# A GRU and an RK4 network on one core: which queue issues the first loads, and in what order

### Which function is being tuned?

```python
# layer 0, a GRU cell, scanned over t
gi = x_t @ W_ih + b_ih;  gh = h @ W_hh + b_hh          # 256 -> 768
r = sigmoid(i_r + h_r);  z = sigmoid(i_z + h_z)
n = tanh(i_n + r * h_n)
h = (1 - z) * n + z * h
x = x + h                                              # the drive of layer 1
# layer 1, four RK4 stages for each t
dq = q - q**3 / 3 - p + drive + tanh(q) @ coupling.T + bias
dp = EPSILON * (q + ALPHA - BETA * p)
out_t = drive_t + q_next                               # q, p clipped to +-20
```

### Which lines change?

SyncE no longer issues `x` (the first three time steps) and the second halves of both weights; ScalarE issues these three at the head of its program, ahead of its first activation. On SyncE the first halves of both weights stand right behind the state, and the biases and `fbias` stand behind them; `coup` and the rest of `x` follow as before. Nothing else is changed.

```diff
@@ block.sync
             sp.dma_start(h[:, :], cond_in).then_inc(ld_state, 16)
-            sp.dma_start(x[:, 0 : XFIRST * W], x_in[:, 0:XFIRST, :].rearrange("p t w -> p (t w)")).then_inc(ld_x0, 16)
-
+            sp.dma_start(wih[:, 0, :], wih_in[:, 0, :]).then_inc(ld_wih[0], 16)
+            sp.dma_start(whh[:, 0, :], whh_in[:, 0, :]).then_inc(ld_whh[0], 16)
             sp.wait_ge(brow_zero, 1)
             sp.dma_start(brow[0:P:32, :], biases_in).then_inc(ld_b, 16)
-            sp.dma_start(wih[:, 0, :], wih_in[:, 0, :]).then_inc(ld_wih[0], 16)
             sp.dma_start(fbias[:, :], fbias_in).then_inc(ld_fb, 16)
-            sp.dma_start(wih[:, 1, :], wih_in[:, 1, :]).then_inc(ld_wih[1], 16)
-            for k in range(2):
-                sp.dma_start(whh[:, k, :], whh_in[:, k, :]).then_inc(ld_whh[k], 16)
             sp.dma_start(coup[:, :, :], coup_in).then_inc(ld_coup, 16)
             sp.dma_start(x[:, XFIRST * W :], x_in[:, XFIRST:, :].rearrange("p t w -> p (t w)")).then_inc(ld_x, 16)
@@ block.scalar
+            act.dma_start(x[:, 0 : XFIRST * W], x_in[:, 0:XFIRST, :].rearrange("p t w -> p (t w)")).then_inc(ld_x0, 16)
+            act.dma_start(wih[:, 1, :], wih_in[:, 1, :]).then_inc(ld_wih[1], 16)
+            act.dma_start(whh[:, 1, :], whh_in[:, 1, :]).then_inc(ld_whh[1], 16)
             act.wait_ge(picks, 1)
             act.activation(tr[:, 0:B], pick_both[:, :], ACT.Tanh).then_inc(tables, 1)
```

### Where does the old version spend its time?

How to read it: one execution, slowest core, us unless ns; L and a number is a source line. 1 busy time by engine, 2 the same in 40 slices (tenths; PEclk the granted TensorE clock), 3 DMA queues, 4 the chain that set the end, 5 groups by cost and what they waited for, 6 DMA issues and landing times.

```text
span 185.5 us, 11313 instructions
## 1 busy us (share of the span) xinstructions
PE 153.4 (83%) x4228; PEld 129.5 (70%) x4228; DVE 171.4 (92%) x911; ACT 139.7 (75%) x776; POOL 127.1 (69%) x422
## 2 busy tenths in 40 slices
PE   0179889989998898998999999899889998989752
PEld 0178778777777787777787877777778777778631
DVE  2699999999999999999999999999999999999994
ACT  6577777777878777778888777787877777877851
POOL 5637777667777776677777666877777667777650
PEclk9999968585557967557555555855675558585765
DMA  3950000000000000000000000000000000000000
GB/s 91 317 227 4 10 9 7 12 11 11 12 12 10 4 12 12 9 11 12 11 11 4 14 12 11 11 12 11 9 5 11 12 11 12 12 11 11 5 7 14
DMA packets 5965, 4.69 MB, mean 25 GB/s; under 512 B 5012, under 2 KB 5140, under 8 KB 5912
## 3 DMA queue, kind: packets, MB, share of 16 engines
q1 hardware_dynamic: 5912, 3.98, 7.4%
HBM read 2.93 MB, written 1.05 MB: 21 GB/s over the span
## 4 chain that ended last, share of the span: by engine, by line
PE 47%; DVE 37%; issue 9%; DMA 3%; ACT 2%; SPq 1%
PE ps_c_other L311 20%; DVE ps_c_other L567 10%; PE ps_c_first L311 9%; PE ps_r L311 5%; DVE cub L567 5%; DVE q L567 5%; DVE base L567 5%; PE ps_h L311 5%; PE ps_i L311 3%; DVE rh L567 3%; DVE t L577 3%; DVE npre L567 3%; DMA whh<-whh_dram 3%; PE ps_unread L385 2%; DVE pacc L567 2%
## 5 line engine op out<-in xcount | busy, mean ns | idle before, releaser
L311 PE MATMUL ps_c_other<-t,cp 128*128 128x32 bf16 (+1 forms) x1152 | 54.7, 186 | 16.4 <-DVE ps_c_other L567 11.2
L311 PEld LDWEIGHTS ps_c_other<-t,cp 128*128 128x128 f16 x1152 | 42.5, 103 | 36.7 <-DVE ps_c_other L567 33.0
L463 ACT ACTIVATE t<-q 128x64 f32<-128x64 f32 x97 | 24.8, 256 | 20.9 <-DVE q L567 20.6
L276 POOL TENSOR_TENSOR base<-sp,sdrive 128x64 f32<-128x64 f32 x64 | 19.2, 322 | 22.5 <-ACT sp L451 22.5
L467 ACT ACTIVATE sq<-q 128x64 f32<-128x64 f32 x128 | 31.2, 244 | 3.9 <-DVE q L570 1.4
L567 DVE SCALAR_TENSOR_TENSOR cub<-sq,q 128x64 f32<-128x64 f32 x128 | 32.1, 251 | 1.6
L567 DVE SCALAR_TENSOR_TENSOR base<-q,base 128x64 f32<-128x64 f32 x128 | 32.3, 253 | 0.0
L577 DVE TENSOR_TENSOR t<-t 128x64 f16<-128x64 f32 x128 | 31.6, 247 | 0.1
L567 DVE SCALAR_TENSOR_TENSOR ps_c_other<-q,base 128x64 f32<-128x64 f32 x96 | 30.8, 320 | 0.1
L311 PE MATMUL ps_r<-xhl,wih 128*128 128x32 f16 x384 | 15.5, 187 | 8.6 <-DVE wih L567 8.5
L385 PE MATMUL ps_unread<-wih 128*128 128x128 f16 x128 | 21.7, 266 | 0.0
(11 more groups left out here) (89 smaller groups left out, 427.8 us busy)
## 6 DMA issues: line engine op xcount, KB each, us to landing
out_dram<-outb SPq DMA_DIRECT2D x32, 32.0 KB, 1.5
x<-x_dram SPq DMA_DIRECT2D x1, 928.0 KB, 7.8
wih<-wih_dram SPq DMA_DIRECT2D x2, 384.0 KB, 3.6
whh<-whh_dram SPq DMA_DIRECT2D x2, 384.0 KB, 5.4
coup<-coup_dram SPq DMA_DIRECT2D x1, 256.0 KB, 6.0
x<-x_dram SPq DMA_DIRECT2D x1, 96.0 KB, 2.2
h<-cond_dram SPq DMA_DIRECT2D x1, 32.0 KB, 1.8
brow<-biases_dram SPq DMA_DIRECT2D x1, 12.0 KB
```

The costliest lines, as they stand in the source:

```text
L276: pool.tensor_tensor(base[s][0][:, :], sp0[s][:, :], sdrive[:, :], ALU.add).then_inc(base_ready[s][0], 1)
L311: return pe.matmul(ps[:, half * B : (half + 1) * B], w[:, k, tile * P : (tile + 1) * P], mov, start=start, stop=True, skip_group_check=True)
L463: act.activation(t[:, :], point[:, :], ACT.Tanh).then_inc(t_ready[s], 1)
```

### What were the times without the change?

| what | value |
|---|---|
| time, median of 3 runs | 187.98 us (187.63 to 187.99) |
| profiled execution, its own time | 187.34 us |
| its span in the profile | 185.5 us |
| PE, PEld busy | 153.4 us (83%), 129.5 us (70%) |
| DVE, ACT, POOL busy | 171.4 us (92%), 139.7 us (75%), 127.1 us (69%) |
| DMA share of the chain that ended last | 3% |
| DMA queue of the loads and stores (q1) | 5912 packets, 3.98 MB |

### What was predicted before the run?

The prologue's end, which every later body waits for, was taken to follow the first `wih` cast's start through a nearly gapless VectorE. Sum: 187.98 + 3.0 - 0.2 + 0.4, about 191.1 us; range 189.0 to 192.6 us.

### Faster or slower?

Change in run time: +1.4%.

| | before | after |
|---|---|---|
| time, median of 4 runs | 187.91 us (187.63 to 187.99) | 190.47 us (190.40 to 190.63) |
| profiled execution: its time, its span | 187.34 us, 185.5 us | 190.40 us, 188.6 us |
| biases cast (`bsp`) starts on ScalarE | 3.92 us | 7.42 us |
| first `wih` cast starts on ScalarE | 5.63 us | 8.17 us |
| low parts of `whh` end on VectorE | 11.69 us | 14.92 us |

The changed kernel is slower by 2.56 us: the ratio is 1.0137, with a 95% interval of 1.0116 to 1.0158. In the two profiled executions all of the difference, 3.1 us, arises before the first coupling matmul; the rest takes the same time in both. The timed runs differ by less than these two because the profiled execution of before was 0.57 us quicker than its median.

What follows compares the result with a forecast made beforehand.

Steps and rivals of the forecast that it cites:

- The biases do not overtake, and land near 7.8 us: Prologue, SyncE's queue: the biases wait behind 768 KB of weights, about 240 KB/us per earlier weight halves, landing near 7.8 us.
- The first `wih` cast starts 3.0 us later: Prologue, ScalarE: after the 0.8 us cast of the biases, the first weight cast starts at 8.6 instead of 5.63 us.
- VectorE loses its idle 0.23 us and nothing more is won from earlier weights: Prologue, VectorE between `wih` and `whh` low parts: all weights have landed, so its idle 0.23 us is saved, no more.
- GpSimd beside VectorE costs 0.4 us: Prologue: GpSimd's work on the biases moves beside VectorE's low parts of the weights, adding 0.4 us.
- The sum, 3.2 us: Whole kernel, through the prologue: plus 3.0, minus 0.2, plus 0.4 us on 187.98 us, about 191.1 us.
- The rival, biases that overtake or land by 5 us: Prologue: ScalarE casts `wih` without waiting, earlier weights save about a microsecond, 187.0 us; chance of faster 0.10.

### Why was the prediction right?

The main cause is the late landing of the biases. They are 12 KB, and behind 768 KB of weights they landed at about 7.4 us instead of 3.7 us, while ScalarE's program has their cast ahead of every weight cast and GpSimd makes their low part, which TensorE waits for. The changed kernel took 190.47 us against 187.91 us. With the order alone changed, and SyncE still issuing everything, the kernel took 189.91 us against 187.71 us: 2.2 us of loss without a second queue. With the changed loads, but ScalarE casting `wih` before the biases and GpSimd's low part of them nearly left out, the kernel took 187.89 us against 187.78 us (ratio 0.9978 to 1.0013). So neither ScalarE's issuing ahead of its own work nor the second queue as such left a measurable loss there. The second queue does have a part in the late landing: with the biases put back ahead of all weights on SyncE's queue, and ScalarE's queue as changed, they landed at 5.6 us. How much of the lateness is due to the order and how much to the second queue, when both are changed, is not separated.

Point by point:

- **The biases do not overtake, and land near 7.8 us.** Right: 7.4 us. The prediction took the first from `fbias`, which had landed just behind the weight half in front of it. Its working came out so near by luck, because two of its sizes were off in opposite ways. It counted 240 KB/us, and from 2.4 to 7.4 us the DMA engines moved 1.70 MB, about 340 KB/us. It allowed ScalarE's queue up to the same again as SyncE's, which at its own rate is 6.7 us and a landing near 9.1 us, and chose 7.8 us, which leaves that queue some 500 KB; in fact the two queues moved nearly the same, 0.89 and 0.81 MB. The Trainium skill, page "DMA: Bandwidth & Descriptors", section "Issuing engines are not separate DMA queues", says that transfers of all issuing engines run on the same 16 DMA engines and interleave. The traces agree: with the biases behind one weight half instead of two they still came at 6.8 us, when a half of the other queue landed too.
- **The first `wih` cast starts 3.0 us later.** The step is right and somewhat too large: 2.54 us. The landing came 0.4 us earlier than estimated, and the next cast starts 0.75 us after the bias cast began, not 0.83 us.
- **VectorE loses its idle 0.23 us and nothing more is won from earlier weights.** Right for this order. All weights had landed by 7.8 us, before ScalarE cast the first of them.
- **GpSimd beside VectorE costs 0.4 us.** This is the term that was mis-sized. The `wih` low parts took 9.03 to 12.30 us, 3.27 us instead of 2.73 us, and the five of `whh` 2.69 us instead of 2.23 us: 1.0 us together. Of this, 0.2 us is no slowing at all but VectorE's wait for ScalarE's second `wih` cast. GpSimd's two-input operation on the biases had slowed VectorE before the change already: it overlapped the first `wih` instruction for 1.05 us, and that one took 1.86 us. Now it overlaps the second for 1.3 us, and that one takes 2.12 us, so the pair lost some 0.3 us more to it; with that operation nearly left out, the second took 0.96 us. The slower `whh` pieces have another source, since they took 2.70 us in that run too. Two of the five are longer, 0.88 and 0.89 us where the same shapes took 0.69 and 0.42 us, and they ran while GpSimd prepared the low part of `coup` (11.64 to 13.01 and 13.10 to 13.97 us), work that before the change overlapped only the last two, one of which took 0.61 us. That it is what slowed them was not tried.
- **The sum, 3.2 us.** The first cast's delay was put too high and VectorE's loss too low, and the two errors nearly cancel, which is luck: in the profiles the first coupling matmul came 3.09 us later. The medians differ by 2.56 us, and so the time, 190.47 us, lies a little under the predicted 191.1 us.
- **The rival, biases that overtake or land by 5 us.** Not borne out: the transfer took 5.3 us from its issue at 2.1 us.

Two things the prediction did not see. It had GpSimd's work on the biases slow VectorE, but not that TensorE waits for that work, which gives the late biases a second route to the end: with ScalarE's wait alone moved behind the `wih` casts the kernel still took 189.19 us against 187.71 us, and TensorE waited 3.36 us for GpSimd. And early second halves can delay a first half: with the biases in front, and the first half of `wih` issued after ScalarE's two halves, that half landed at 7.3 us and the kernel took 189.66 us.

What stays open: an order of need over both queues, with biases and first halves both ahead of the second halves, was not tried, so whether two queues can gain here is not known.

### What carries over to other kernels?

Before reordering loads, write down the order in which each engine's program waits for them: an early transfer gains nothing behind a late one that the same engine waits for first. A few kilobytes that an engine waits for first belong ahead of hundreds: with one queue, moving 12 KB behind 768 KB cost 2.2 us. A second queue does not take its transfers out of the way. With the biases ahead of all weights on their own queue, they came at 5.6 us while the other queue was loading and at 3.7 us without it. A late input also moves the work made from it into another stretch, where a neighbour may pay for it: here, once ScalarE no longer waited for the biases ahead of the `wih` casts, GpSimd's work on them fell beside VectorE's low parts of `whh`, which took 3.70 us instead of 2.23 us.

### What did the runs show of the hardware?

The kernels with the same loads in the same order (the changed kernel and three of the experiments) had the biases at 7.42, 8.02, 8.79 and 7.69 us in their profiled executions, though they issued every transfer within 0.1 us of each other, until the biases: a landing among full queues moves by more than a microsecond from one execution to another.

A two-input operation of VectorE that began while GpSimd ran a two-input one was slowed about until that one ended: the instruction of 2.12 us began at 10.18 us, and GpSimd's ran from 9.69 to 11.49 us, so 0.81 us were left after it, of the 0.96 us that it takes alone. The Trainium skill, page "SBUF — State Buffer", section "Who interferes with whom", states that a VectorE instruction with two SBUF inputs contends with a GpSimd instruction that reads SBUF, over ports that only one of the two can hold, so that the later one waits. The trace agrees there, and less so beside GpSimd's one-input operations, which read SBUF too. In the changed kernel VectorE's first `wih` instruction began at 9.03 us, when such an operation had run since 7.47 us and had 0.57 us to go, and took its 0.96 us. In the kernel before, a two-input subtraction of VectorE on `x` began at 3.76 us, 0.07 us into the same operation, and took 0.97 us, where it took 0.36 us in the changed kernel with GpSimd idle: slowed, but not held until that operation ended at 5.82 us. The profile's spans on GpSimd are rough, so this is an observation and not a rule.
